# Graph layer and expert layer in one kernel: scatters without a bound, an addition moved behind another operation, routing signals carried by operations

## The diff under test

Three things. The scatters of edge records carry no bound any more, and the table has more rows, so that every position that can come up lies in it. In the fused pipeline VectorE does the second addition of a tile's sums (`add_last(1)`) before `norm_out` and no longer behind it. In the routing, the signal `ohx_ready` and a last wait are gone: TensorE waits for the count that the last addition of `route` raises; and the sum and reciprocal of the exponentials stand behind the six small operations on the counts.

```diff
-        srt = nc.dram_tensor("sorted_edges", [ROWS, REC], F32, kind="Internal").ap()
+        srt = nc.dram_tensor("sorted_edges", [ROWS + TB * (HIGH + STEP), REC], F32, kind="Internal").ap()
...
                     gp.indirect_dma_start(out=srt[:, :], out_offset=bass.IndirectOffsetOnAxis(ap=posi[:, c * CHUNK + t:c * CHUNK + t + 1], axis=0),
-                                          in_=rec[c % 2][:, t, :], in_offset=None, bounds_check=ROWS - 1,
-                                          oob_is_err=False).then_inc(scat[c % 2], 16)
+                                          in_=rec[c % 2][:, t, :], in_offset=None).then_inc(scat[c % 2], 16)
...
             pe.wait_ge(s["hr_sb"], 2 * NT + 2)
-            pe.wait_ge(s["ohx_ready"], 1)
+            pe.wait_ge(s["rt_v"], sum(6 + b - a for a, b in GROUPS))
...
-                if t1 == NT:
-                    dve.wait_ge(rt, k + 6 + n_)
...
                 stages((((1, pairx, 0), (4, swish, 0), (9, routed, 0)), ((-1, hot, 0),), ((0, add_last(0), 0), (3, norm_in, 5)),
-                        ((3, norm_out, 2), (0, add_last(1), 0), (2, norms, 0))))
+                        ((0, add_last(1), 0), (3, norm_out, 2), (2, norms, 0))))
...
-            dve.sem_inc(s["ohx_ready"], 1)
             dve.memset(zer[:, :], 0.0)
             keys3 = [L, NE + 1, NT]
-            dve.wait_ge(s["ex_out"], 1)
-            dve.tensor_reduce(m1[:, :], le[:, :, :], AX.X, ALU.add).then_inc(v, 1)
-            dve.wait_ge(v, own())
-            dve.reciprocal(prob[:, :], m1[:, :]).then_inc(s["prob_rdy"], 1)
 
             dve.wait_ge(s["rk_ps"], 1)
             dve.tensor_scalar(cni[:, :], ps[7][:, 0:NE + 1], float(L - 1), None, ALU.add).then_inc(v, 1)
...
             dve.tensor_scalar(off[:, :], slf[:, :], float(L), None, ALU.mult).then_inc(v, 1)
             dve.wait_ge(v, own())
 
             cells = (NE + 1) * NT
+            dve.wait_ge(s["ex_out"], 1)
+            dve.tensor_reduce(m1[:, :], le[:, :, :], AX.X, ALU.add).then_inc(v, 1)
+            dve.wait_ge(v, own())
+            dve.reciprocal(prob[:, :], m1[:, :]).then_inc(s["prob_rdy"], 1)
             dve.tensor_tensor(cum[:, :, :], ps[6][:, 0:cells].rearrange("p (e t) -> p e t", t=NT), off[:, :].unsqueeze(2).broadcast_to(keys3),
                               ALU.add).then_inc(v, 1)
```

More of the change, by code:

```diff
@@ L289, in gnn_moe @@
             xf_ready tx_ps tx_sb h_ps h_sb hr_ps hr_sb g4_ps g4_sb g_ps g_read
-            ex_in ex_out ohx_ready rt_v rk_ps rows_out prob_rdy prob_out vals_rdy hot_rdy list_ps ids_rdy moe_rdy
+            ex_in ex_out rt_v rk_ps rows_out prob_rdy prob_out vals_rdy hot_rdy list_ps ids_rdy moe_rdy
             mh_ps mh_sb my_ps my_v my_sb
```

## What the kernel has to compute

```python
def _L0_gnn_ref(x, rbf_r, factor_r, sph_v0, sph_v1, W_down, ..., j, i):
    N = x.shape[0]                                        # 3125 nodes, 256 wide; 53125 edges
    _x = x @ W_down + b_down                              # [N, 64]
    l0_pair = _x[j] * rbf_r * factor_r                    # j = dst, i = src
    agg0 = jax.ops.segment_sum(l0_pair, i, num_segments=N)
    agg1 = jax.ops.segment_sum(l0_pair[:, None, :] * sph_v1, i, num_segments=N)
    aggh = jax.ops.segment_sum(l0_pair[:, None, :] * sph_v0, i, num_segments=N)
    l0_node = _x * agg0 @ W_up0 + b_up0
    l1_node = jnp.sum(jnp.square(_x[:, None, :] * agg1 @ W_up1), axis=1)
    lh_node = jnp.sum(jnp.square(_x[:, None, :] * aggh @ W_uph), axis=1)
    node = jnp.concatenate([l0_node, l1_node, lh_node], axis=-1)
    h = jax.nn.silu(_layernorm(node @ W_n1 + b_n1, ln_g, ln_b))
    return h @ W_n2 + b_n2 + x

def _L0_ffn_ref(x, W1, b1, Wg, bg, Wd, bd):
    H = jax.nn.gelu(xf @ W1 + b1, approximate=False)      # hidden 1024
    probs = jax.nn.softmax((H @ Wg + bg) / TEMP, axis=-1) # 8 experts
    assign = jnp.argmax(probs, axis=-1)
    for e in range(Wd.shape[0]):
        y = H @ Wd[e] + bd[e]
        sel = (assign == e)[:, None]
        out = out + jnp.where(sel, probs[:, e:e + 1] * y, 0.0)

x = x + _L0_gnn_ref(_layernorm(x), ...)
x = x + _L0_ffn_ref(_layernorm(x)[None], ...)[0]
```

## Baseline

| | |
|---|---|
| time, median of 3 | 1068.3 us (1067.42 to 1070.1) |
| profiled execution | 1064.49 us, span 1062.8 us |
| busy: PE, DVE, ACT, POOL | 72%, 68%, 31%, 47% |
| POOL, scatters at L515 | 416, 409.7 us busy, 985 ns each |
| mean granted clock of TensorE | 0.785 |
| granted clock 593 to 895 us | 0.96 |

### Profiler output for the unedited kernel

The page is one execution under the profiler, slowest core; times in us unless marked ns, Lnnn a source line. Parts: engine busy times, 40 slices in busy tenths (PEclk is TensorE's granted clock), DMA queues, the critical chain, the costliest instruction groups (busy, mean ns, idle before and its releaser), DMA issues.

```text
span 1062.8 us, 20376 instructions
## 1 busy us (share of the span) xinstructions
PE 761.0 (72%) x6902; PEld 626.7 (59%) x6903; DVE 718.7 (68%) x1857; ACT 332.0 (31%) x772; POOL 498.8 (47%) x542
## 2 busy tenths in 40 slices
PE   3455673333577777667666369999999997499995
PEld 2444442222465566555555247888888886388884
DVE  5879859857688887899887677777877753422221
ACT  2123341122223322222210024555555546022220
POOL 0376777777776777766777201010101010144442
PEclk9865676556667666776665599999999999599998
DMA  8788467556644454443532311232322194345551
GB/s 264 208 204 215 121 167 191 157 146 162 172 130 106 115 145 124 123 131 103 138 98 65 107 38 58 73 110 73 91 92 90 69 359 158 104 151 174 172 175 67
DMA packets 113243, 144.73 MB, mean 136 GB/s; under 512 B 48383, under 2 KB 82645, under 8 KB 113015
## 3 DMA queue, kind: packets, MB, share of 16 engines
q1 hardware_dynamic: 72839, 80.92, 28.8%
q0 software_dynamic: 18880, 37.98, 11.5%
q10 hardware_dynamic: 21424, 24.56, 7.0%
HBM read 79.51 MB, written 64.53 MB: 136 GB/s over the span
## 4 chain that ended last, share of the span: by engine, by line
PE 55%; DVE 19%; issue 10%; POOL 8%; DMA 3%; ACT 2%; ACTq 0%; POOLq 0%; DVEq 0%; SPq 0%
PE bank L901 10%; PE bank L1138 10%; PE bank L1020 9%; POOL sorted_edges L515 8%; DVE arena L1310 4%; PE bank L984 3%; PE bank L993 3%; PE bank L962 3%; DVE work L1321 3%; PE bank L881 3%; PE bank L1128 2%; PE bank L1013 2%; PE bank L1044 2%; PE bank L858 2%; DVE work L1326 2%
## 5 line engine op out<-in xcount | busy, mean ns | idle before, releaser
L515 POOL DMA_INDIRECT sorted_edges<-work x416 | 409.7, 985 | 178.9 <-issue 166.7
L901 PE MATMUL bank<-recs,w_sb 80*64 80x144 f32 (+2 forms) x912 | 105.3, 404 | 62.1 <-DVE arena L1380 26.6
L901 PEld LDWEIGHTS bank<-recs,w_sb 80*64 80x64 f32 (+2 forms) x912 | 88.3, 198 | 76.4 <-issue 76.4
L528 POOL TENSOR_SCALAR v<-mv 128x2 f32<-128x2 f32 x27 | 10.4, 387 | 260.0 <-DVE mv L1582 224.5
L1138 PE MATMUL bank<-arena 128*128 x464 | 106.0, 382 | 0.0
L1310 DVE TENSOR_SCALAR arena<-keys,arena 128x101 bf16<-128x101 bf16 x416 | 99.3, 340 | 0.1
L1020 PE MATMUL bank<-work,w_sb 128*128 128x128 f32 x800 | 99.3, 277 | 0.0
L1020 PEld LDWEIGHTS bank<-work,w_sb 128*128 128x128 f32 x800 | 95.1, 192 | 1.2
L612 ACT ACTIVATE arena<-bank,from_p 128x1024 bf16<-128x1024 f32 x52 | 57.7, 1110 | 121.2 <-PE bank L831 104.1
L1138 PEld LDWEIGHTS bank<-arena 128*128 128x128 f32 x464 | 86.6, 191 | 11.5 <-issue 0.4
L858 PE MATMUL bank<-arena,uppb 128*128 128x101 bf16 x416 | 39.6, 261 | 73.3 <-DVE work L1321 73.3
(11 more groups left out here) (222 smaller groups left out, 1400.7 us busy)
## 6 DMA issues: line engine op xcount, KB each, us to landing
arena<-in_edge_rows SPq DMA_DIRECT2D x26, 584.0 KB, 4.6
sorted_edges<-work SPq DMA_DIRECT2D x8, 1850.0 KB
node_rows<-arena ACTq DMA_DIRECT2D x25, 512.0 KB, 4.7
arena<-in_L_ffn_Wd SPq DMA_DIRECT2D x8, 1024.0 KB, 14.3
arena<-sorted_edges SPq DMA_DIRECT2D x25, 296.0 KB, 4.1
sorted_edges<-work POOLq DMA_INDIRECT x416
w_sb<-sorted_edges SPq DMA_DIRECT2D x19, 296.0 KB
sorted_edges<-work SPq DMA_DIRECT2D x3, 1665.0 KB
```

What stands on the lines that cost most here:

```text
L515: gp.indirect_dma_start(out=srt[:, :], out_offset=bass.IndirectOffsetOnAxis(ap=posi[:, c * CHUNK + t:c * CHUNK + t + 1], axis=0), in_=rec[ ...
L901: done = nc.tensor.matmul(ps[3 + q // 2][h * P:(h + 1) * P, q % 2 * BW:(q % 2 + 1) * BW], sl_ring[n % SL_RING][0:CAPS[part], b, 0:P], sl_o ...
```

## Expected

The prediction took GpSimd's 416 scatters as close to a wall throughout the first stage, really waited for at about 200. Its terms, -8 (bound), -0.5 (addition) and +0.3 (routing), gave 1060 us, range 1050 to 1069.

## On the chip

Run time stayed within half a per cent, down by 0.45%.

Over 20 executions of each the changed kernel took 1066.94 us (1058.47 to 1071.34), the kernel before 1070.87 (1066.50 to 1080.09): ratio 0.9955, 95% interval 0.9934 to 0.9975, so 4.8 us faster (2.7 to 7.1); the two medians lie 3.9 us apart. The prediction had 8.3 us off its 1068.3. The addition was moved ahead of the operation that ends the norm, as the diff shows, and not behind it, as the title has it.

What follows compares the result with a forecast made beforehand.

Steps and rivals of the forecast that it cites:

- GpSimd's scatters are a wall where the others wait for them, and a bound costs 0.04 us of each of some 200: First stage: dropping the bound saves 0.04 us per scatter, 17 us off GpSimd's chain, of which 8 us count.
- The addition fits into the wait for the root, 0 to 1 us, in the filling: Fused tiles: VectorE's second addition (0.45 us) moves into the 1.00 us root wait, worth 0 to 1 us, in the filling.
- The routing costs 0.3 us: Routing: ranks start about 0.25 us sooner, but sum and reciprocal now precede the cumulated positions, +0.3 us net.
- The store of the probabilities: Routing: the store starts some 1.5 us later, but had landed long before the lists were ready at 915.3, so free.
- The steady tiles stay as they are: Fused tiles: TensorE is back to back there, so a shorter VectorE chain gains only in the filling, 0 to 1 us.

## Afterwards

### Why the prediction was wrong in size and right in sign

The main cause of the 4.8 us is VectorE's second addition of a tile's sums, moved ahead of the operation that waits for GpSimd's root. It acts where the tile pipeline fills, the first 66 to 73 us of the second stage. With the order alone changed the kernel was 3.1 us faster (ratio 0.9971, 0.9945 to 0.9997); order and routing together, with the bound kept, gave 4.1 us (0.9962, 0.9935 to 0.9988); the routing alone gave nothing (1.0025, 0.9997 to 1.0053), and taking the bound away alone 1.5 us by its middle, not to be told from none (0.9986, 0.9958 to 1.0013). The intervals of the parts are about as wide as the parts, so the split is good to some 3 us; what the order does, the traces show directly.

**How the order shortens the filling.** TensorE computes a tile's sums in two halves in the same PSUM bank. Each half has to be read by an addition of VectorE before TensorE can compute the next one, so the next tile's first half waits for this tile's second addition. In the kernel before, this addition (L1534) stood behind an operation (L1597) that waits for GpSimd's root. In the first tiles TensorE has little other work and waits for it:

```profile
621.32 0.71 PE L962 MATMUL bank<-arena 128*64 128x144 f32 x8 [3.19 <-DVE arena L1534]
...
629.63 0.48 DVE L1597 SCALAR_TENSOR_TENSOR work<-work,r,bet 128x256 f32<-128x256 f32 x1 [1.00 <-POOL r L530]
630.15 0.45 DVE L1534 TENSOR_TENSOR arena<-arena,bank 128x288 f32<-128x288 f32 x1
630.75 0.71 PE L962 MATMUL bank<-arena 128*64 128x144 f32 x8 [1.98 <-DVE arena L1534]
```

TensorE idles 3.19 us in the fifth distance between tiles and 1.98 us in the sixth. With only the order changed, the same two tiles:

```profile
625.99 0.71 PE L962 MATMUL bank<-arena 128*64 128x144 f32 x8 [1.54 <-DVE arena L1534]
...
631.79 0.71 PE L962 MATMUL bank<-arena 128*64 128x144 f32 x8 [1.18 <-DVE arena L1534]
...
633.29 0.45 DVE L1534 TENSOR_TENSOR arena<-arena,bank 128x288 f32<-128x288 f32 x1
633.63 0.71 POOL L530 TENSOR_TENSOR r<-v,minus_half 128x2 f32<-128x2 f32 x1 [0.18 <-POOL v L528]
633.88 0.71 PE L962 MATMUL bank<-arena 128*64 128x144 f32 x8 [0.33 <-DVE arena L1534]
634.38 0.48 DVE L1597 SCALAR_TENSOR_TENSOR work<-work,r,bet 128x256 f32<-128x256 f32 x1 [0.64 <-POOL r L530]
```

The addition comes before the root is ready: the 3.19 us are 1.54 now and the 1.98 us are 0.33. A wait of 1.18 us for the tile's first addition opens ahead of the latter, so by idle time alone little is won.

**The larger part comes by TensorE's clock.** In the kernel before, the granted clock has risen to 1.00 (2.4 GHz) and then falls back to 0.50 (1.2 GHz) twice for 3.4 us (the first line below is the 3.19 us wait, at full clock). With only the order changed it stays at 1.00 from its rise to the end of the filling (last line). The columns are the stretch and its length in us; busy us and instructions of PE, of PEld (TensorE's weight load), DVE, ACT and POOL; the granted clock, the DMA share and GB/s:

```profile
618.10:621.30 3.20, 0.03 (x2) 0.01 (x1) 1.95 (x6) 0.42 (x1) 1.11 (x2) 1.00 0.35 95
622.90:626.30 3.40, 2.88 (x11) 1.83 (x8) 2.87 (x5) 1.46 (x5) 0.00 (x0) 0.50 0.02 5
640.00:643.40 3.40, 3.40 (x24) 2.43 (x20) 3.37 (x6) 0.20 (x1) 0.00 (x0) 0.50 0.00 0
...
618.90:670.15 51.25, 41.64 (x369) 33.03 (x370) 42.92 (x85) 21.60 (x66) 5.55 (x10) 1.00 0.17 50
```

The table has the distances between the first operations of successive tiles in the filling, with the mean clock granted in each; how long after the first of these operations the clock rose; how long it was at 0.50 again after that; and the length of the whole filling. "Bound alone" is the kernel before with only the bound taken away; two of the kernels are the changed one with a small memset put into two issue gaps of each chunk, and with the last of every 16 scatters left out.

| trace | order | 5th | 6th | 7th | 8th | clock rises after | at 0.50 again | filling |
|---|---|---|---|---|---|---|---|---|
| before | old | 8.44 (0.95) | 9.43 (0.86) | 9.04 (0.88) | 10.52 (0.94) | 15.3 us | 6.8 us | 70.1 us |
| routing alone | old | 8.43 (0.95) | 9.43 (0.87) | 9.03 (0.87) | 10.53 (0.95) | 15.2 us | 6.8 us | 70.1 us |
| order alone | new | 8.05 (1.00) | 7.88 (1.00) | 8.69 (1.00) | 8.79 (1.00) | 15.1 us | none | 66.4 us |
| changed, with memsets | new | 8.07 (1.00) | 7.87 (1.00) | 8.69 (1.00) | 8.79 (1.00) | 15.4 us | none | 66.4 us |
| changed | new | 9.79 (0.92) | 7.86 (1.00) | 8.69 (0.95) | 10.16 (0.88) | 19.5 us | 3.4 us | 69.5 us |
| order and routing | new | 9.73 (0.92) | 7.87 (1.00) | 8.70 (0.95) | 11.48 (0.74) | 19.4 us | 6.8 us | 71.1 us |
| bound alone | old | 10.10 (0.84) | 10.70 (0.77) | 9.04 (0.94) | 10.24 (0.89) | 19.4 us | 10.2 us | 72.7 us |
| fifteen of sixteen scatters | new | 11.18 (0.50) | 9.57 (0.81) | 8.68 (0.95) | 10.14 (0.88) | 32.8 us | 3.4 us | 72.6 us |

When the clock rises is not the order's doing, so like has to be compared with like. Where it rose after 15 us (the first four rows) the new order saves 3.7 us: TensorE is idle 14.8 us of the filling where it was 15.6, and busy 51.6 us where it was 54.5, for the same matmuls. So some 0.8 us come from waiting and 2.9 from the clock. Where it rose after 19.4 to 19.5 us (the next three) the new order saves 3.2 and 1.6 us. The last row has no partner with the old order.

What the order takes away is the first fall. In all three traces of the old order the clock fell to 0.50 between 0.6 and 1.6 us after TensorE had come back from an idle of 3.2 to 3.3 us; in the four traces of the new order that were at full clock at that place the idle is 1.5 to 1.6 us, and the clock stayed. The second fall it does not take away for certain: it follows an idle of 2.24 us that stands in all eight traces, and came in all three with the old order and in three of five with the new one.

The changed kernel and the one with memsets differ only in these memsets, which cost no time, and still the clock rose after 19.5 us in the one and 15.4 in the other. The Trainium skill, "TensorE: Matmul & The Clock Gate", Part 1, has the moment of the rise vary from run to run of the same kernel; these two traces agree.

**Step by step.**

- *GpSimd's scatters are a wall where the others wait for them, and a bound costs 0.04 us of each of some 200.* This was the largest term, 8 of the 8.3 us, and it failed twice. The price was estimated from gathers without a bound (0.967 us) beside two kinds of scatters with one (0.982 and 1.017), which differ in more than the bound, and 0.04 is more than the 0.015 us between the gathers and the scatters in question. (The first four gathers were put at 0.94 to 0.95 us; the first of them took 1.10.) The same scatter without the bound takes 0.972 us, so the bound costs 0.010 us, 4 us over 416. And GpSimd was no wall to take them from: with 33 us of its scatters left out the kernel gained only about 5, and GpSimd waited 58.5 us for VectorE's records after its first scatter where it had waited 15.6. A cadence of 1.287 us that fills 535 of 549 us looks like a wall, but the chain through VectorE and TensorE is hardly shorter. The profile before said so late in the stage: from 340 us on VectorE hardly waited for scatters.
- *The addition fits into the wait for the root, 0 to 1 us, in the filling.* The place was right and the size was not: 3.1 us with the order alone. The step judged TensorE from a steady tile (back to back, 10.87 us before and after) and did not look at the first tiles, where the wait for the addition stood in the kernel's own trace, 3.19 and 1.98 us idle; and it had no term for the clock, which gave the larger part.
- *The routing costs 0.3 us.* Not shown. From the last reading of the gate to the first gather it is 15.09 to 15.12 us in the three traces with the old routing, 14.99 in the three that have the new one and no bound, and 15.26 in the two that have the new one with the bound; why these two differ is not known. Either way it is too small to be seen in the times. The store of the probabilities was issued 0.94 us later and not 1.5, and landed 5.5 us after that, well before the lists of nodes were ready (at 915.0 us), as forecast.
- *The steady tiles stay as they are.* From the first to the last reading of the gate it is 233.5 us in all traces, within 0.1.

So the sign came out right although the largest term failed: of its 8 us the runs show 0.7 to 1.5 by their middles, and most of the gain came from the term that had been put at 0 to 1 us. That the forecast is no further off is in good part luck.

What stays open: how much of the 4.8 us the bound gives. By the middles of the runs it is 0.7 to 1.5 us (0.9955 with it against 0.9962 without, and 0.9986 alone), within the spread. The spread goes in part with TensorE's clock. Over 141 executions, each compared with others of its own kernel, the time falls by 2.8 us for each 0.01 of mean granted clock, and that accounts for about half of the variance. With this slope taken out (an estimate), the order alone still gives 2.6 us (0.7 to 4.4) and the bound alone 1.1 (0.6 slower to 2.9 faster). The traces show it in the first stage: with all scatters in place it ends between 591.9 and 594.3 us in the four traces with a granted clock of 0.70 in 280 to 400 us, at 597.5 and 598.4 in the two with 0.68, and at 599.4 in the one with 0.60.

### What to carry to other kernels

An engine that is busy without a gap is not yet the wall: its partners may need the same time, so leave out a slice of its work and see what comes back (here about 5 of 33 us). Look at the filling of a software pipeline by itself, since a wait that steady tiles hide can stand open in the first ones, and there it can also cost clock (here 3.7 us, of which some 2.9 by the clock). And where the executions of one kernel spread over 13 us, two profiles can't weigh a change of 5: compare the same stretch at the same clock, and repeat the times.

### What the runs showed of the hardware that was not expected

- An indirect scatter of 128 rows of 300 bytes takes GpSimd 0.982 us with a bound and 0.972 without; the issue gap is 0.30 us in both.
- A one-column memset of 0.12 us between two scatters cost no time: it went into that gap.
- TensorE's granted clock fell from 1.00 to 0.50 within 1.6 us after an idle of 3.2 to 3.3 us, in three traces of three. After an idle of 2.24 us it fell in six traces of eight, and after one of 1.5 to 1.6 us it stayed at 1.00 in four of four.
